# Edge keys and positions written by ScalarE in the dense sweeps, and a third sweep that adds three matmul parts in PSUM, on one Trainium2 core

**Profiler page.** One profiled execution on the slowest core, in us unless ns is written; L12 is line 12 of the kernel. 1 busy time (PEld: TensorE's weight loads), 2 busy tenths in 40 slices (PEclk: granted clock), 3 DMA queues, 4 the chain that ended last, 5 costly groups with the idle time before them and its releaser, 6 DMA issues.

```text
span 5870.0 us, 237574 instructions
## 1 busy us (share of the span) xinstructions
PE 4746.8 (81%) x84724; PEld 4402.8 (75%) x84725; DVE 4612.1 (79%) x9533; ACT 3250.2 (55%) x6033; POOL 3914.8 (67%) x3742
## 2 busy tenths in 40 slices
PE   0669999999997999999998677777777777777778
PEld 0668888888886888888888566666666666666668
DVE  6677777777776777777776798989888898888894
ACT  1047777877877777777776333333333333333333
POOL 3727777777773777777775377777777777777750
PEclk6779999999998999999999699999999999999996
DMA  3033233333333343343321233333333333333321
GB/s 113 16 55 73 61 72 65 69 72 62 72 62 66 61 73 70 63 74 60 72 50 37 73 85 85 84 82 84 82 83 83 82 84 84 83 82 83 82 71 28
DMA packets 573330, 416.71 MB, mean 71 GB/s; under 512 B 144518, under 2 KB 467241, under 8 KB 572112
## 3 DMA queue, kind: packets, MB, share of 16 engines
q1 hardware_dynamic: 466364, 300.00, 23.3%
q0 software_dynamic: 106384, 109.91, 8.3%
HBM read 260.43 MB, written 148.78 MB: 70 GB/s over the span
## 4 chain that ended last, share of the span: by engine, by line
POOL 24%; DVE 22%; issue 21%; PE 19%; DMA 6%; DVEq 4%; ACT 3%; SPq 0%; POOLq 0%; ACTq 0%
POOL cells L775 20%; DVE key_words L1746 6%; DMA cells<-col_ab 5%; PE psum L1139 5%; DVE key_words L1737 3%; DVE key_words L1736 3%; PE psum L1250 2%; PE psum L1112 2%; DVE hit L1784 2%; DVE key_words L1756 2%; PE psum L1238 2%; DVE key_words L1752 2%; PE psum L1063 1%; POOL arena L769 1%; POOL edge_rows_b L769 1%
## 5 line engine op out<-in xcount | busy, mean ns | idle before, releaser
L789 POOL DMA_INDIRECT ring<-table,staged x1688 | 1758.8, 1042 | 723.7 <-issue 623.9
L1677 DVE TENSOR_TENSOR arena<-number_twice,key_words 128x2048 bf16<-128x2048 int16 (+1 forms) x1176 | 1219.1, 1091 | 7.5 <-issue 3.9
L775 POOL DMA_INDIRECT cells<-arena,stage_words x768 | 829.6, 1080 | 500.3 <-ACT arena L890 233.3
L885 ACT CAST rows<-psum 128x784 bf16<-128x784 f32 x1372 | 1047.6, 820 | 144.4 <-PE psum L1112 138.8
L885 ACT CAST x_rows<-psum 128x784 bf16<-128x784 f32 x1372 | 1044.0, 819 | 141.4 <-PE psum L1112 139.9
L1139 PE MATMUL psum<-thirds,rows 64*128 64x192 bf16 x19208 | 1093.4, 246 | 0.4 <-issue 0.4
L1139 PE MATMUL psum<-thirds,x_rows 64*128 64x192 bf16 x19208 | 1076.5, 245 | 9.8 <-issue 3.4
L1112 PE MATMUL psum<-arena 64*128 64x98 bf16 x18816 | 886.6, 208 | 240.2 <-ACT edge_rows_b L890 86.7
L775 POOL DMA_INDIRECT cells<-edge_rows_b,stage_words x768 | 818.3, 1066 | 350.4 <-issue 204.8
L921 ACT ACTIVATE key_words<-key_words 128x128 f32<-128x128 f32 x1248 | 388.2, 311 | 1100.6 <-DVE key_words L1756 1091.1
L1238 PE MATMUL psum<-thirds,key_words 128*128 128x192 bf16 x4800 | 612.8, 249 | 470.2 <-DVE key_words L1737 391.6
(11 more groups left out here) (232 smaller groups left out, 6428.6 us busy)
## 6 DMA issues: line engine op xcount, KB each, us to landing
cells<-col_ab SPq DMA_DIRECT2D x48, 1690.0 KB
stage_words<-cells SPq DMA_DIRECT2D x1248, 65.0 KB
key_words<-in_attr SPq DMA_DIRECT2D x211, 256.0 KB
attr_now<-in_attr SPq DMA_DIRECT2D x192, 256.0 KB
ring<-table,staged POOLq DMA_INDIRECT x1688
cells<-arena,stage_words POOLq DMA_INDIRECT x768
cells<-edge_rows_b,stage_words POOLq DMA_INDIRECT x768
table<-rows SPq DMA_DIRECT2D x2, 1568.0 KB, 8.1
```

The costliest lines, as they stand in the source:

```text
L775: pool.indirect_dma_start(cells.rearrange("d p (c w) -> (d p c) w", w=EDGE), bass.IndirectOffsetOnAxis(ap=slot_rows[:, c * TILES + t:c * T ...
L789: pool.indirect_dma_start(ring[:, r, j, :], None, tables[2], bass.IndirectOffsetOnAxis(ap=staged[:, r, j:j + 1], axis=0),).then_inc(gather ...
L885: nc.scalar.copy(slot_counts(b, q), quad_counts(unit_of(s, b, q))).then_inc(copied_a[k], 1)
L1677: nc.vector.tensor_tensor(hits, number_twice[:, 0:width_of, :].unsqueeze(1).to_broadcast([P, BATCH // 2, width_of, 2]), keys_of[:, keys_at ...
```

**Old kernel.**

| what | value |
|---|---|
| time, median of three runs | 5874.98 us |
| the profiled execution's own time | 5871.73 us |
| its span | 5870.0 us |
| busy: PE, PEld | 4746.8 us (81%), 4402.8 us (75%) |
| busy: DVE, ACT, POOL | 4612.1 us (79%), 3250.2 us (55%), 3914.8 us (67%) |
| mean granted clock of TensorE | 0.939 of full speed |
| chain that ended last | POOL 24%, DVE 22%, issue 21%, PE 19%, DMA 6% |
| costliest line of that chain | POOL `cells` L775, 20% |

**Task.**

```python
edge_index = jnp.stack([src, dst])
h = jnp.maximum(_layernorm(x), 0.0)
x = x + _L0_gnn_ref(h, edge_index)          # twice: segment_sum(h[src], dst), a relu between
h = jnp.maximum(_layernorm(x), 0.0)
x = x + _L1_gnn_ref(h, edge_index, edge_attr_64, ...)

# _L1_gnn_ref
h = jnp.concatenate([x[row], edge_attr], axis=1)
h = jax.nn.relu(h @ w1a + b1a) @ w1b + b1b
summed = jax.ops.segment_sum(h, col, num_segments=n)
agg = summed / jnp.maximum(counts, 1.0)[:, None]
out = jnp.concatenate([x, agg], axis=1)
return jax.nn.relu(out @ w2a + b2a) @ w2b + b2b
```

**Modification.** In the dense sweeps ScalarE, and no longer GpSimd, writes key and position behind the rows, directly after it has copied the rows. A semaphore `rows_free`, raised by GpSimd in the middle of the next group's eight scatters once a buffer's rows have landed, tells ScalarE that the buffer may be written again.

In the third sweep `fetch` adds the three parts in PSUM: twelve matmuls of 64 columns replace four of 192, and VectorE's reduction over the parts goes. The add of the edge rows reads PSUM directly and comes behind the compare that makes `hit_c`. One packed bf16 compare makes both masks, where two operations with a scalar from a column did. The scattered window has 144 columns instead of 160.

```diff
-SPREAD = 160
+SPREAD = 144
-        lo_at = sb("lo_at", [P, 2])
+        lo_at = sb("lo_at", [P, 2, 2], BF16)
...
+                def gather_rows():
+                    pool.sem_inc(rows_free, ND * OF_PARCEL + 2)
+                    gather_all()
+
                 def sort_rows():
+                    pool.sem_inc(rows_free, 2)
                     for c in range(ND * OF_PARCEL):
                         b, d = c % 2, c // OF_PARCEL
-                        halves = edge_rows[b].bitcast(I16).rearrange("p t (w u) -> p t w u", u=2)[:, :, D, :]
-                        half_of_c, at = divmod(c, ND * OF_PARCEL // 2)
-                        after(pool, cells_landed[b], GROUP_LANDED * (c // 2))
-                        nc.gpsimd.tensor_copy(halves[:, :, 1].bitcast(BF16), keys_of[half_of_c][:, at * TILES:(at + 1) * TILES])
-                        nc.gpsimd.tensor_copy(halves[:, :, 0], dst_rel[:, NP + c, :]).then_inc(rows_indexed, 1)
                         pool.wait_ge(blank_filled, 16 * (d + 1))
                         pool.wait_ge(rows_indexed, c + 1)
-                        pool.wait_ge(rows_copied, c + 1)
                         for t in range(TILES):
+                            if c and t == TILES // 2:
+                                pool.wait_ge(cells_landed[1 - b], GROUP_LANDED * ((c - 1) // 2 + 1))
+                                pool.sem_inc(rows_free, 1)
                             pool.indirect_dma_start(
...
                         if q == ROWS_AFTER and not isinstance(s, int):
                             act.wait_ge(rows_made, k * (NT - 2) + s - 1)
-                            act.wait_ge(rows_indexed, k * (NT - 2) + s - 1)
+                            act.wait_ge(rows_free, k * (NT - 2) + s - 1)
                             act.nop(nofuse=True)
                             nc.scalar.copy(edge_rows[b][:, :, 0:D],
                                            bank(2 * ((b + q + 1) % UNITS)).rearrange("p (t d) -> p t d", d=D))\
                                 .then_inc(rows_copied, 1)
+                            halves = edge_rows[b].bitcast(I16).rearrange("p t (w u) -> p t w u", u=2)[:, :, D, :]
+                            nc.scalar.copy(halves[:, :, 1].bitcast(BF16),
+                                           keys_of[k][:, bass.ds((s - 2) * TILES, TILES)])
+                            nc.scalar.copy(halves[:, :, 0], dst_rel[:, bass.ds(s + (NP + k * (NT - 2) - 2), 1), :]
+                                           .rearrange("p g t -> p (g t)")).then_inc(rows_indexed, 1)
...
-                    here = bank(4 + b)[:, k * 3 * D:(k + 1) * 3 * D]
+                    here = bank(4 + b)[:, k * D:(k + 1) * D]
...
                         for j in range(2):
-                            mm = pe.matmul(here, masks[b][:, j, k * P:(k + 1) * P],
-                                           thirds[:, min(cell_of, SELF - 1) * 2 + j].rearrange("p a d -> p (a d)"),
-                                           start=(j == 0), stop=(j == 1))
+                            for a in range(3):
+                                mm = pe.matmul(here, masks[b][:, j, k * P:(k + 1) * P],
+                                               thirds[:, min(cell_of, SELF - 1) * 2 + j, a, :],
+                                               start=(j == 0 and a == 0), stop=(j == 1 and a == 2))
...
-                    nc.vector.tensor_scalar(masks[b][:, 0, :], spread_keys[b], lo_at[:, 0:1], None, ALU.is_equal)
-                    nc.vector.tensor_scalar(masks[b][:, 1, :], spread_keys[b], lo_at[:, 1:2], None, ALU.is_equal)\
-                        .then_inc(masked, 1)
+                    nc.vector.tensor_tensor(
+                        masks[b].rearrange("p j (e u) -> p j e u", u=2),
+                        spread_keys[b].rearrange("p (e u) -> p e u", u=2).unsqueeze(1).to_broadcast([P, 2, P, 2]),
+                        lo_at[:].unsqueeze(2).to_broadcast([P, 2, P, 2]), ALU.is_equal).then_inc(masked, 1)
 
                 def sum_cells(s, n):
                     b, here = s % 2, held[s % HELD]
-                    dve.wait_ge(fetched, n * STEPS + s + 1)
-                    if s >= 2 or not (isinstance(n, int) and n == 0):
-                        dve.wait_ge(cell_msg, n * STEPS + s - 1)
-                    dve.nop(nofuse=True)
-                    nc.vector.tensor_reduce(pre_c[b], cell_sums(b).rearrange("p k a d -> p k d a"), AX.X, ALU.add)\
-                        .then_inc(thirds_summed, 1)
                     if s >= 2 or not (isinstance(n, int) and n == 0):
                         dve.wait_ge(cell_scattered, n * STEPS + s - 1)
                         dve.nop(nofuse=True)
                     rel = here.bitcast(I16).rearrange("p k (w u) -> p k w u", u=2)[:, :, D, 0:1]
                     nc.vector.tensor_tensor(hit_c[b], number[:].unsqueeze(1).to_broadcast([P, 2, SPREAD]),
                                             rel.to_broadcast([P, 2, SPREAD]), ALU.is_equal)
-                    dve.wait_ge(thirds_summed, n * (2 * STEPS) + s * 2 + 1)
+                    dve.wait_ge(fetched, n * STEPS + s + 1)
                     dve.nop(nofuse=True)
-                    nc.vector.tensor_tensor(pre_c[b], pre_c[b], here[:, :, 0:D], ALU.add).then_inc(thirds_summed, 1)
+                    nc.vector.tensor_tensor(pre_c[b], bank(4 + b, 2 * D).rearrange("p (k d) -> p k d", k=2),
+                                            here[:, :, 0:D], ALU.add).then_inc(pre_made, 1)
```

More of the change, by code:

```diff
@@ L375, in gnn_kernel @@
         rank_step = sem("rank_step")
-        rows_sorted = sem("rows_sorted")
         attr_now_loaded = sem("attr_now_loaded")
@@ L379, in gnn_kernel @@
         rows_indexed = sem("rows_indexed")
+        rows_free = sem("rows_free")
         rows_copied = sem("rows_copied")
@@ L388, in gnn_kernel @@
         fetched = sem("fetched")
-        thirds_summed = sem("thirds_summed")
+        pre_made = sem("pre_made")
         cell_msg = sem("cell_msg")
@@ L480, in hot_at @@
             return hot[trio % 2].rearrange("p (m h u) -> p m h u", h=CELLS, u=2)
-        def cell_sums(b):
-            return bank(4 + b)[:, 0:2 * 3 * D].rearrange("p (k a d) -> p k a d", k=2, a=3)
         def quad_counts(u):
@@ L801, in _ @@
                     pool.wait_ge(plan_ready, 1)
-                    either(pool, sort_rows, gather_all)
-                    pool.sem_inc(rows_sorted, 1)
+                    either(pool, sort_rows, gather_rows)
                 elif k == 1:
@@ L918, in relu_cells @@
                     b = s % 2
-                    act.wait_ge(thirds_summed, n * (2 * STEPS) + s * 2 + 2)
+                    act.wait_ge(pre_made, n * STEPS + s + 1)
                     act.nop(nofuse=True)
@@ L1232, in fetch @@
                                                  max_val=NT - 1)
-                        mm = pe.matmul(here, masks[b][:, j, k * P:(k + 1) * P],
-                                       thirds[:, bass.ds(block_of, 1)].rearrange("p t a d -> p (t a d)"),
-                                       start=True, stop=True)
+                        for a in range(3):
+                            mm = pe.matmul(here, masks[b][:, j, k * P:(k + 1) * P],
+                                           thirds[:, bass.ds(block_of, 1), a, :].rearrange("p t d -> p (t d)"),
+                                           start=(a == 0), stop=(a == 2))
                     else:
                         for j in range(2):
-                            mm = pe.matmul(here, masks[b][:, j, k * P:(k + 1) * P],
-                                           thirds[:, min(cell_of, SELF - 1) * 2 + j].rearrange("p a d -> p (a d)"),
-                                           start=(j == 0), stop=(j == 1))
+                            for a in range(3):
+                                mm = pe.matmul(here, masks[b][:, j, k * P:(k + 1) * P],
+                                               thirds[:, min(cell_of, SELF - 1) * 2 + j, a, :],
+                                               start=(j == 0 and a == 0), stop=(j == 1 and a == 2))
                 mm.then_inc(fetched, 1)
@@ L1368, in _ @@
             nc.vector.tensor_copy(ident_b[:], ident[:]).then_inc(cell_consts, 1)
-            nc.vector.tensor_copy(lo_at[:, 0:1], lo_i[:]).then_inc(cell_consts, 1)
+            nc.vector.tensor_copy(lo_at[:, 0, :], lo_i[:].to_broadcast([P, 2])).then_inc(cell_consts, 1)
             dve.wait_ge(cell_consts, 5)
-            nc.vector.tensor_scalar(lo_at[:, 1:2], lo_at[:, 0:1], float(P), None, ALU.add).then_inc(cell_consts, 1)
+            nc.vector.tensor_scalar(lo_at[:, 1, :], lo_at[:, 0, :], float(P), None, ALU.add).then_inc(cell_consts, 1)
             dve.wait_ge(dst_c_loaded, 16)
@@ L1879, in _ @@
             dve.wait_ge(table_cast, 6)
-            dve.wait_ge(rows_sorted, 1)
+            dve.wait_ge(rows_free, ND * OF_PARCEL + 2)
             for b in range(2):
```

**Outcome.** Faster: a run takes 3.6% less time than it did.

The changed kernel took 5671.78 us (median of four runs, 5659.7 to 5675.74), the kernel before 5876.39 us beside it: ratio 0.9644, interval 0.9624 to 0.9664, so 205 us less. The forecast was 5645 us, faster; the measured time lies inside its range.

What follows compares the result with a forecast made beforehand. The prediction took GpSimd's sort to bound the dense sweeps and VectorE the third sweep, with GpSimd and TensorE close behind. 5875 - 150 (dense) - 80 (third) = 5645 us, range 5530 to 5800; faster 0.87.

Steps and rivals of the forecast that it cites:

- 150 us in the dense sweeps: Dense sweeps: TensorE's waits for ScalarE's row copy, 0.80 us for each of 192 groups, should nearly go, about 150 us.
- 80 us in the third: Third sweep: VectorE stops being the limit; of 125 us over 1,248 steps, 80 us are counted as gain.
- GpSimd's gathers at 1.86 us a step: Third sweep: GpSimd needs 1023.0 + 304.6 us for 990 gathers in 715 steps, 1.86 us a step, close behind VectorE.
- The most that GpSimd's limit was said to leave: Third sweep: GpSimd's limit, like TensorE's, leaves about 0.10 us a step to gain, 125 us over 1,248 steps.
- the deduction to 80 us: Third sweep: 125 us counted as only 80 us, since two loaded engines, GpSimd and TensorE, must mesh.
- TensorE's price: Third sweep's fetch: twelve matmuls at 0.073 us cost 0.37 us more a step, taking TensorE from 1.48 to 1.85 us.
- The way to slower that the prediction named: Third sweep's fetch: twelve exposed weight loads, matmuls at 0.127 us, 2.5 us a step, about 6395 us; slower had chance 0.10.
- Freeing the buffer half a group earlier: Dense sweeps: a buffer freed half a group earlier helps remove the waits, counted within the about 150 us.
- another term that the prediction put at nothing: Dense sweeps: ScalarE's two small index copies fit into its idle time, so no cost was counted.

**Why the prediction was right.**

**The outcome.** The forecast was 230 us less, 150 us in the dense sweeps and 80 us in the third. The kernel became 205 us faster (5876.39 to 5671.78 us) mainly because VectorE no longer sets the pace of the third sweep. With only the sum of the three parts moved into PSUM, and the add that reads it put behind the compare, the kernel took 5717.02 us instead of 5876.97 us, 160 us less. The other part is the sort's index copies, taken off GpSimd: with these changes to the dense sweeps alone it took 5813.58 us, 63 us less. That the total came so near is in part luck: in the profiled executions the dense sweeps gave 61 us less than forecast and the third sweep 44 us more.

**The third sweep: right in kind, undersized.** The prediction held that VectorE was the limit and that cutting its step would run into GpSimd's gathers at 1.86 us a step. After the change the step is 1.855 us, and gathers and issue time fill 1198.5 of 1200 us. That GpSimd is the limit was tested: with half of the gathers left out the step fell to 1.741 us in a single run. The most that GpSimd's limit was said to leave, 0.10 us a step or 125 us over 1,248 steps, was reached in full (2419.1 to 2295.0 us, 124 us). The step that failed here is the deduction to 80 us, because two loaded engines would have to mesh: TensorE, busy 1.45 us of a step, was not the second loaded engine.

**TensorE's price: wrong; it was the reason for the deduction.** The prediction priced a 64-column bf16 fetch matmul by the 64-column f32 matmuls of the plain groups, 0.073 us, and added 0.37 us a step. The fetch matmuls took 0.045 us each: 12 x 0.045 = 0.54 us a step against 4 x 0.127 = 0.51 us before. TensorE's busy time in a step stayed about where it was, 1.45 us (1.48 us before), and not the 1.85 us of the prediction.

The way to slower that the prediction named, every weight load exposed at the old matmul's price, would have given 2.5 us a step and about 6395 us. In the trace after, a run of twelve fetch matmuls takes 0.51 us and its twelve weight loads, beside it, 0.45 us. A single matmul is 0.195 us long on average, so the others follow at an estimated (0.51 - 0.195)/11 = 0.029 us: the weight loads are hidden. The Trainium skill, "TensorE: Matmul & The Clock Gate", section "Back-to-back issue gap", gives about 25 ns as the issue floor up to 64 columns and, for a sustained stream of weight loads and matmuls, about 81 ns at 128 columns. It has no sustained figure for 64 columns; the 29 ns estimated from this trace stand near its floor.

**What was not needed.** The packed masks and the 144 columns alone shorten the third sweep by 73 us; beside the sum in PSUM no gain of theirs shows. The sweep with the sum alone was 2272.9 us long, with all parts 2295.0 us. GpSimd's gather took 1023 ns in the one and 1034 ns in the other, and 1688 x 11 ns = 19 us is most of that difference; why it is longer stays open, since with masks and columns alone it took 1004 ns. So the 125 us are a cap only at a given price of the gather: with the sum alone the sweep became 146 us shorter.

**The dense sweeps: the mechanism right, the size too large.** The prediction took TensorE's waits for ScalarE's row copy, 74.5 us in 93 waits from 400 to 1900 us or 0.80 us for each group of edges, to be worth 150 us over 192 groups. In that window those waits fell to 12.5 us in 6. But the stages ahead of the third sweep became only 89 us shorter in the profiled execution of the changed kernel, and 60 to 68 us in two others with the same dense code. The step that failed: the wait that the change adds, GpSimd waiting in the middle of a group for the group before to land, was not priced. Behind the blank fill, a transfer of 1690 KB in one piece for every four groups, it grew to 7 us, went over to ScalarE and TensorE, and ended in a stretch at half of TensorE's clock. With the fill sent in quarters these waits went from 53.7 to 0.3 us in 1200 us, the third sweep began 121 us earlier than before, and the kernel took 5619.4 us. The quarters took away GpSimd's waits for the fill itself as well, 20.2 us in the same 1200 us, so what the late landings alone cost was not isolated.

Freeing the buffer half a group earlier, which the prediction counted with the gain, was not needed in full: with the release put ahead of the last of a group's eight scatters instead of the fifth the kernel took 5640.71 us, 31 us less than the changed kernel.

The last 30 us of the forecast 150 point to another term that the prediction put at nothing, holding that ScalarE's two index copies fit into its idle time. TensorE's short waits for ScalarE's other copies, 18.6 + 7.7 us from 320 to 3200 us before, are 27.4 + 18.2 us in the kernel with the fill in quarters, 19 us more. The waits for the row copy that went were 86.7 + 56.1 = 142.8 us in the same stretch, and 143 - 19 = 124 us is close to the 121 us measured. The two index copies, which take about 0.23 us each, would explain the longer waits, but this was only argued from the trace.

**What to carry to other kernels.**

When the limiting engine is relieved, the next engine's own time is the cap of the gain: add up its operations with their issue gaps first, and stop cutting the first engine when that cap is reached. A wait that a change moves forward is a new wait, to be priced with the slowest landing that other transfers can cause; here a large transfer in one piece stalled three engines behind it, and cutting it into pieces was worth 52 us. A matmul's cost is better read from rows of the same type and weights than of the same width alone: here 64 columns cost 0.073 us in f32 and 0.045 us in bf16.

**What the runs showed of the hardware.**

A run of twelve pairs of weight load and 64-column bf16 matmul went at an estimated 0.029 us a pair, from 0.51 us for the run and 0.195 us for one; so twelve fetch matmuls of 64 columns cost hardly more than four of 192 (0.54 and 0.51 us a step). After one stall, in which TensorE idled for 2.52 us, its granted clock fell from 1.00 to 0.50, from 2.4 to 1.2 GHz, for about 3 us. And GpSimd's indirect DMAs added up one by one: 1198.5/897 = 1.336 us each with the 0.30 us between two, by which 1688 of them are 2255 us of a sweep of 2295 us. A 1690 KB fill in one DMA held back the landing of scatters by so much that GpSimd waited up to 7.0 us for them; in quarters those waits went from 53.7 to 0.3 us in 1200 us.
